# Block distance, linear attention and sign-weight FFN: first norm from a quadratic form, unsplit value-key products, a late norm factor and a new order

### What does this kernel compute?

```python
# x: (4, 1, 128, 128); 4 images of 256 tokens, 64 pixels a token; 512 blocks; C = 512; HID = 2048; 16 heads of 32
h = (sq_a[:, :, None] - 2.0 * einsum('bkl,nk->bln', uf, blocks) + sq_b) / 64       # (1024 tokens, 512)
q, k, v = layernorm(h) @ w_qkv.T ; q, k = relu(q), relu(k)                         # per head
vk  = einsum('bhen,bhdn->bhed', pad_ones(v), k)                                    # 33 x 32 per head and image
out = einsum('bhed,bhdn->bhen', vk, q) ; out = out[:32] / (out[32] + 1e-15)
h = h + out @ w_proj.T + b_proj
y = layernorm(h)
hidden = relu(y @ sign(up).T * up_scale) ; h = h + (hidden @ sign(down).T) * down_scale * output_scale
```

### Which lines change?

- The first norm's variance is a quadratic form: S = bc bc^T (`s_sb`, 65 x 66) from the centred blocks, T = S times the tokens' features (8 matmuls), times the features again and summed on VectorE (`prod`, `var1`). h is not needed for it.
- h is made later, in the bank of the projection: two matmuls, then the twelve of the projection, bias included (`bp`, added to the row of squares). ScalarE then copies the sum to `h_sb` with the per-token constant; the statistics of the second norm are read from the bank.
- The value-key and output products take float32 operands in one matmul call each (4 calls for a tile, not 12); q, G, v and VK are no longer split.
- `x2` is only h less its mean; the factor 1/sd of the second norm (`rs2`) is applied after the FFN, in `scale_sums`.
- All engines get a new order, written out by hand up to the FFN; GpSimd does no more low halves of keys, queries or transposes; it splits `w_proj` in four parts after `xa_done`; loads are in a new order, `uf_t` is loaded once; tiles lie at new places in SBUF.
- No part of the first two FFN steps runs ahead for half a chunk ("early up") any more.

```diff
+            pe.wait_ge(bc_done, 1)
+            for t in range(CT):
+                last = mm(ps[0:NF, 3, 0:XW], bc[:, t, 0:NF], bc[:, t, 0:XW], start=(t == 0), stop=(t == CT - 1))
+            last.then_inc(s_done, 1)
...
+            weights(0)
+            for t in range(TT):
+                cols = slice(t % TPC * XW, (t % TPC + 1) * XW)
+                last = mm(ps[:, t // TPC, cols], uc[0:NF, t_cols[t]], s_sb[0:NF, :], start=True, stop=True)
+            weights(1)
+            k_unit(0)
+            k_unit(1)
...
+            k_unit(2)
+            k_unit(3)
+            weights(2)
+            mm(ps[:, 7, :], pick[:], bt[:], start=True, stop=True).then_inc(hp_done, 1)
+            for i in range(4):
+                pe.wait_ge(kl_done, i + 1)
+                q_unit(i)
+            pe.wait_ge(xa_done, 1)
+            key_sums(0)
+            key_sums(1)
...
-                    for g in range(CT):
-                        for j, (a, b) in enumerate(three):
-                            last = mm(o[:, g // 2, g % 2, :], gs[a][0:XW, i % 2, g_cols[g]], vs[b][0:XW, g, :],
-                                      start=(j == 0), stop=(j == 2))
+                for g in range(CT):
+                    last = mm(o[:, g, :], g_sb[0:XW, b % 2, g_cols[g]], v[0:XW, g].rearrange("p h e -> p (h e)"),
+                              start=True, stop=True)
...
-                        for j, (a, b) in enumerate(three):
-                            last = mm(o[:, g // 2, g % 2, :], qs[i // TPC][a][:, g, (i % TPC) * P:(i % TPC + 1) * P],
-                                      vks[b][:, b_i % 2, g, :], start=(j == 0), stop=(j == 2))
+                    last = mm(o[:, g, :], q_sb[:, t // TPC, g, t_cols[t % TPC]], vk[:, t // TPB % 2, g, :],
+                              start=True, stop=True)
...
+            def proj_unit(t):
+                bank = proj_bank[t]
+                mm(ps[:, bank, :], u1[:, t_cols[t]], ha[:], start=True, stop=False)
+                mm(ps[:, bank, :], u2[0:ONE + 1, t_cols[t]], hb[0:ONE + 1, :], start=False, stop=False)
+                pe.wait_ge(atl_done, t + 1)
+                for g in range(CT):
+                    for j, (x, y) in enumerate(three):
+                        last = mm(ps[:, bank, :], ats[x][:, t % 2, g, :], wps[y][:, g, :],
+                                  start=False, stop=(g == CT - 1 and j == 2))
...
+            def norm2(t):
+                chain(nc.vector.bn_stats(st2[:, t, :], ps[:, bank, :]))
+                nc.vector.bn_aggr(mv2[:, t, :], st2[:, t, :]).then_inc(mv2_done, 1)
+                nc.vector.tensor_scalar(x2[:, t % 2, :], ps[:, bank, :], mv2[:, t, 0:1], None,
+                                        ALU.subtract).then_inc(x2_done, 1)
...
+            dve.wait_ge(t_done, 2)
+                last = nc.vector.tensor_tensor(
+                    prod[:, rows, 0:NF], ps[:, half, 0:TPC * XW].rearrange("p (t f) -> p t f", t=TPC)[:, :, 0:NF],
+                    xu[:, rows, 0:NF], ALU.mult).then_inc(tmul_done, 1)
+            chain(nc.vector.reduce_sum(var1[:], prod[:, :, 0:NF], mybir.AxisListType.X))
+            nc.vector.tensor_scalar(ve1[:], var1[:], 1.0 / C, 0.0, ALU.mult, ALU.max).then_inc(ve1_done, 1)
...
-                nc.vector.tensor_tensor(sums_of(t), ps[:, acc_bank[chunk][i], :], ds_b[:],
-                                        ALU.mult).then_inc(mul_done, 1)
+                nc.vector.scalar_tensor_tensor(sums_of(t), ps[:, acc_bank[chunk][i], :], rs2[:, t:t + 1], ds_b[:],
+                                               op0=ALU.mult, op1=ALU.mult).then_inc(mul_done, 1)
```

More of the change, by code:

```diff
@@ L20 @@
 NH = P // HD
-G1 = P + NH
+HE = HD + 1
+G1 = NH * HE
 BIAS, ONE = 64, 96
-XW = ONE + 2
+NF = PIX + 1
+XW = NF + 1
 HALF = 0.5
@@ L156, in vit_tower @@
[L156 to L169, removed]
-        ffn = [("up", 0), ("up", 1)] + [(kind, s + (kind == "up") * 2) for s in range(10) for kind in ("down", "up")]
-        for step, more in zip(ffn, side + [[]]):
-            order += [step] + more
-            pe_order += [step] + more
@@ L174, in vit_tower @@
[L174 to L189, removed]
-            return (tc_done, by_pool.index(key) + 1) if key in by_pool else low_half(key)
@@ new lines, in vit_tower @@
+        v_step = sem("v_step")
+        side = [[("VK", 3), ("q", 7)]]
+        for t in range(TPC, TT):
+            side += [[("out", t)], [("aT", t)], [("proj", t)], [], [("xT", t)]]
+        ffn = [("up", 0), ("up", 1)] + [(kind, s + (kind == "up") * 2) for s in range(10) for kind in ("down", "up")]
+        steps = [key for step, more in zip(ffn, side + [[]]) for key in [step] + more]
+        k_bank = (2, 3, 0, 1, 2, 3, 4, 5)
+        q_bank = (2, 3, 0, 1, 6, 7, 0, 1)
+        g_bank = (4, 5, 2, 3)
@@ L197, in vit_tower @@
+        at_bank = (4, 5, 4, 4, 6, 6, 6, 6)
+        xt_bank = (5, 5, 4, 5, 6, 6, 6, 6)
+        proj_bank = (6, 7, 6, 7, 7, 7, 7, 7)
+        out_bank = (0, 2, 0, 2, 6, 6, 6, 6)
+        acc_bank = ((2, 3, 4, 5), (6, 7, 2, 3))
         g_cols = [slice(g * P, (g + 1) * P) for g in range(CT)]
+        t_cols = [slice(t * P, (t + 1) * P) for t in range(TT)]
         x2t = [(x2t0_hi, x2t0_lo), (x2t1_hi, x2t1_lo)]
         three = [(0, 0), (0, 1), (1, 0)]
-        qs, vs, gs, vks, wps, ats, xas, ks = (((q0_hi, q0_lo), (q1_hi, q1_lo)), (v_hi, v_lo), (g_hi, g_lo),
-                                              (vk_hi, vk_lo), (wp_hi, wp_lo), (at_hi, at_lo), (xa_hi, xa_lo),
-                                              (k_hi, k_lo))
@@ L204, in is_k @@
[L204 to L228 removed]
+        wps, ats, xas, ks = (wp_hi, wp_lo), (at_hi, at_lo), (xa_hi, xa_lo), (k_hi, k_lo)
@@ L231, in vit_tower, with by_group, x2t_at @@
+        def two_banks(first):
+            return ps[:, first:first + 2, :].rearrange("p a (g c) -> p (a g) c", g=2)[:, :, 0:G1]
+        def by_group(bank):
+            return ps[:, bank, :].rearrange("p (g c) -> p g c", g=CT)
+        def x2t_at(t, part):
+            return x2t[t // TPC][part][:, :, t_cols[t % TPC]]
         last_hi, last_lo = (half[:, 0].rearrange("p g c -> p (g c)") for half in ats)
@@ L242, in _, with load_w @@
             w_v = w_qkv.rearrange("(t p) c -> p t c", p=P)
+            def load_w(i, half):
+                rows, cols = slice(2 * half, 2 * half + 2), slice((C, 0, 2 * C)[i], (C, 0, 2 * C)[i] + C)
+                sp.dma_start(w_sb[:, rows, cols], w_v[:, rows, cols]).then_inc(ld_w[2 * i + half], 16)
             sp.dma_start(blk[:], blocks.rearrange("(t p) j -> p t j", p=P)).then_inc(ld_blk, 16)
+            load_w(0, 0)
+            load_w(0, 1)
+            sp.dma_start(uf_raw[0:PIX, :], uf_t).then_inc(ld_uf, 16)
+            load_w(1, 0)
+            sp.dma_start(uft[:], uf_tok).then_inc(ld_uft, 16)
+            load_w(1, 1)
+            load_w(2, 0)
+            load_w(2, 1)
             sp.dma_start(bt[PIX:P, :], blocks_t).then_inc(ld_sq, 16)
             sp.dma_start(bt[0:PIX, :], blocks_t).then_inc(ld_bt, 16)
-            for i, col in enumerate((C, 0, 2 * C)):
-                for half in range(2):
-                    rows = slice(2 * half, 2 * half + 2)
-                    sp.dma_start(w_sb[:, rows, col:col + C], w_v[:, rows, col:col + C]).then_inc(ld_w[2 * i + half], 16)
-                    if i == 0 and half == 0:
-                        sp.dma_start(uf_raw[0:PIX, :], uf_t).then_inc(ld_uf, 16)
-                        sp.dma_start(uf_raw[PIX:P, :], uf_t).then_inc(ld_uf, 16)
-                if i == 0:
-                    sp.dma_start(uft[:], uf_tok).then_inc(ld_uft, 16)
-            sp.dma_start(bp_b[:], b_proj.to_broadcast([P, C])).then_inc(ld_bp, 16)
+            sp.dma_start(bp[PIX:PIX + 1, :], b_proj).then_inc(ld_bp, 16)
             sp.dma_start(wp_raw[:], w_proj.rearrange("(t p) c -> p t c", p=P)).then_inc(ld_wp, 16)
@@ L415, in _, with high_half @@
[L415 to L422 removed]
+            def high_half(a, cols, bank, hi):
+                copy(a[0:ONE + 1, cols], ps[0:ONE + 1, bank, :], ACT.Copy).then_inc(hi, 1)
@@ L424, in sign_up, with x2_high, root2 @@
+            def x2_high(t):
+                act.wait_ge(xt_done, t + 1)
+                copy(x2t_at(t, 0), by_group(xt_bank[t]), ACT.Copy).then_inc(xth_done, 1)
+            def root2(chunk):
+                act.wait_ge(mv2_done, (chunk + 1) * TPC)
+                cols = slice(chunk * TPC, (chunk + 1) * TPC)
+                nc.scalar.activation(sd2[:, cols], mv2[:, cols, 1], ACT.Sqrt, bias=eps[:]).then_inc(sd2_done, 1)
             def sign_up(step, c):
@@ new lines, in _ @@
+            act.wait_ge(eps_set, 1)
+            nc.scalar.activation(sd1[:], ve1[:], ACT.Sqrt, bias=eps[:]).then_inc(sd1_done, 1)
+            act.wait_ge(m_done, 2)
+            high_half(ma, slice(C, 2 * C), 5, m_hi)
+            act.wait_ge(ld_sq, 16)
+            nc.scalar.activation(bt[PIX:P, :], bt[PIX:P, :], ACT.Square, bias=shift[PIX:P, 1:2]).then_inc(bt_sq, 1)
+            act.wait_ge(m_lo, 2)
+            bias_row(mb, slice(C, 2 * C), 5, m_row)
```

(306 more changed lines are left out.)

700 lines of the change are left out of this document (211 added, 489 removed).

### What does the profiler show before the change?

One profiled execution on the slowest core, in us unless ns is written; L12 is line 12 of the kernel. 1 busy time (PEld: TensorE's weight loads), 2 busy tenths in 40 slices (PEclk: granted clock), 3 DMA queues, 4 the chain that ended last, 5 costly groups with the idle time before them and its releaser, 6 DMA issues.

```text
span 223.0 us, 2821 instructions
## 1 busy us (share of the span) xinstructions
PE 202.3 (91%) x954; PEld 163.4 (73%) x954; DVE 127.5 (57%) x240; ACT 100.8 (45%) x184; POOL 57.8 (26%) x67
## 2 busy tenths in 40 slices
PE   7789607999999859999999999999999999999991
PEld 7355205878988749887888878888888888888870
DVE  6588999576768886652645535332375242423265
ACT  5266404797128316262461626453636353544520
POOL 5274960286325392002020030000054000000022
PEclk9999965999999976999999999999999999999997
DMA  5995099000000199000000000000022000000005
GB/s 146 302 387 178 9 390 356 1 1 0 4 0 0 34 363 368 37 0 0 4 0 0 0 3 0 0 0 0 0 94 94 4 0 0 0 0 0 0 0 188
DMA packets 9115, 16.53 MB, mean 74 GB/s; under 512 B 1296, under 2 KB 1296, under 8 KB 9104
## 3 DMA queue, kind: packets, MB, share of 16 engines
q1 hardware_dynamic: 9104, 16.39, 21.1%
HBM read 14.30 MB, written 2.10 MB: 74 GB/s over the span
## 4 chain that ended last, share of the span: by engine, by line
PE 74%; DVE 14%; ACT 3%; DMA 3%; issue 2%; SPq 2%; POOL 0%; ACTq 0%; POOLq 0%
PE ps L818 27%; PE ps L833 24%; PE ps L952 6%; PE ps L917 4%; PE ps L937 3%; PE ps L878 3%; DMA uft<-uf_tok 3%; DVE t L554 2%; PE ps L894 2%; PE ps L865 1%; DVE t L725 1%; DVE st L601 1%; PE ps L866 1%; DVE x L732 1%; DVE h_sb L765 1%
## 5 line engine op out<-in xcount | busy, mean ns | idle before, releaser
L818 PE MATMUL ps<-x2t_hi,up_sgn 128*128 128x512 f32 (+1 forms) x136 | 53.2, 392 | 0.0
L818 PE MATMUL ps<-x2t_lo,up_sgn 128*128 128x512 f32 (+1 forms) x136 | 52.4, 387 | 0.0
L833 PE MATMUL ps<-dn_sgn,hid_hi 128*128 128x512 f32 x120 | 47.0, 392 | 0.0
L833 PE MATMUL ps<-dn_sgn,hid_lo 128*128 128x512 f32 x120 | 46.7, 389 | 0.0
L634 DVE CAST hid_hi<-hid 128x512 fp32r<-128x512 f32 x31 | 13.9, 448 | 56.8 <-ACT hid L433 56.7
L433 ACT ACTIVATE hid<-ps,us 128x512 f32<-128x512 f32 x32 | 22.0, 688 | 50.7 <-PE ps L818 50.6
L818 PEld LDWEIGHTS ps<-x2t_hi,up_sgn 128*128 128x128 f32 x136 | 27.1, 199 | 4.5
L818 PEld LDWEIGHTS ps<-x2t_lo,up_sgn 128*128 128x128 f32 x136 | 27.0, 199 | 4.6
L378 POOL TENSOR_TENSOR h_sb<-scaled,h_sb 128x512 f32<-128x512 f32 x6 | 7.8, 1329 | 79.6 <-DVE scaled L646 79.6
L833 PEld LDWEIGHTS ps<-dn_sgn,hid_lo 128*128 128x128 f32 x120 | 22.5, 188 | 4.6
L833 PEld LDWEIGHTS ps<-dn_sgn,hid_hi 128*128 128x128 f32 x120 | 22.5, 188 | 4.6
(11 more groups left out here) (158 smaller groups left out, 350.3 us busy)
## 6 DMA issues: line engine op xcount, KB each, us to landing
up_raw<-w_up SPq DMA_DIRECT2D x4, 1024.0 KB, 8.4
w_sb<-w_qkv SPq DMA_DIRECT2D x6, 512.0 KB, 7.6
dn_raw<-w_down SPq DMA_DIRECT2D x2, 1024.0 KB, 7.2
out<-h_sb SPq DMA_DIRECT2D x8, 256.0 KB, 2.0
dn_raw<-w_down SPq DMA_DIRECT2D x1, 1536.0 KB, 13.0
wp_raw<-w_proj SPq DMA_DIRECT2D x1, 1024.0 KB, 11.9
uf_raw<-uf_t SPq DMA_DIRECT2D x2, 256.0 KB, 5.3
dn_raw<-w_down SPq DMA_DIRECT2D x1, 512.0 KB, 3.1
```

Source lines behind the costliest of these rows:

```text
L818: last = mm(ps[:, step % 2, tokens], up_sgn[:, step % 2, t, :], x2t[chunk][part][:, t, tokens], start=(part == 0 and t == 0), stop=(part = ...
L833: last = mm(ps[:, acc_bank[chunk][i], :], half[:, step % 2, i * P:(i + 1) * P], dn_sgn[:, step % 2, :], start=(begin and part == 0), stop= ...
```

### How fast was the old version?

| | |
|---|---|
| median of 3 runs | 222.17 us (221.9 to 224.56) |
| profiled execution, span | 223.0 us |
| TensorE matmul busy | 202.3 us (91%), 954 records |
| TensorE weight load busy | 163.4 us (73%) |
| VectorE busy | 127.5 us (57%), 240 |
| ScalarE busy | 100.8 us (45%), 184 |
| GpSimd busy | 57.8 us (26%), 67 |
| chain that ended last | PE 74%, DVE 14%, ACT 3%, DMA 3% |
| granted TensorE clock, 40 slices of 5.6 us | full, but 0.5 to 0.6 in the sixth and seventh (28 to 39 us), 0.6 in the fifteenth |

### Did it help?

New time over old: 0.9386, so faster.

The kernel after takes 209.75 us (209.42 to 210.01, 4 runs) against 223.37 us (221.9 to 224.9, 4 runs) of the kernel before in the same comparison: a ratio of 0.9386 (95% interval 0.9333 to 0.9439), 13.6 us less. The profiled execution took 209.85 us, its span is 208.0 us; the span before was 223.0 us. In some runs of a kernel the mean granted clock is lower and the time some per cent longer; ratios and intervals leave such runs out, medians and ranges do not.

The account below looks back on a forecast made before the run. TensorE was taken as the bound, busy 91% of the span. 222.2 - 11.1 (first wait) - 5.1 (x2) - 5.4 (records) + 1.4 (quadratic form) = 202, plus 4.5 of stalls: 206.5 us, range 201.5 to 213.5.

Parts of the forecast that it names:

- the first wait: TensorE idle 8.6 us for the first norm, then about 2.5 us lost at half clock; all 11 us taken back.
- The wait for x2: TensorE's 3.6 us wait in the second norm and about 1.5 us of slow clock behind it should mostly go.
- Unsplit products: Value-key and output products in one call each: 48 of 144 matmul records fewer, 5.4 us saved.
- The quadratic form: First norm's variance from the tokens and a 65 x 66 matrix: adds about 1.4 us of TensorE work.
- new stalls: Between features and feed-forward part, VectorE's 27 us in fixed order against TensorE's 30 us: 4.5 us set against the gain.
- The stretch that I feared: Features to feed-forward part: VectorE's order stops TensorE several times, the clock halves, 15 us given back, 222 us.
- The sum: Whole kernel: 222.2 us less the savings plus the quadratic form gives 202, with 4.5 us of stalls 206.5 us.
- the second half clock: Slow clock behind TensorE's wait for x2, about 1.5 us, which should mostly go.

### Why was the prediction right?

**The main cause.** The kernel got faster mainly because GpSimd no longer works beside the small operations of the first norm. In the kernel before, VectorE and GpSimd did this side by side (start us, us, operation):

```profile
22.59 4.09 DVE L554 TENSOR_TENSOR t<-y 128x8 f32<-128x8 f32 x1
26.71 1.18 DVE L555 TENSOR_TENSOR t<-t,ve 128x8 f32<-128x8 f32 x1
27.93 1.19 DVE L556 TENSOR_SCALAR t<-t 128x8 f32<-128x8 f32 x1
29.15 1.18 DVE L557 TENSOR_TENSOR rs<-y,t 128x8 f32<-128x8 f32 x1
30.36 1.18 DVE L613 TENSOR_TENSOR rr<-rs 128x8 f32<-128x8 f32 x1
```

```profile
22.13 4.52 POOL L343 TENSOR_TENSOR wp_lo<-wp_raw,wp_hi 128x2048 fp32r<-128x2048 f32 x1
26.61 4.91 POOL L349 TENSOR_TENSOR h_sb<-h_sb,bp_b 128x512 f32<-128x512 f32 x4
```

With the old norm, the old factor and the old order, and only GpSimd's work moved (the split of the projection weights behind the features, the bias ahead of the first transpose), the kernel took 213.84 us, a ratio of 0.9577 to the kernel before (0.9499 to 0.9656), of the whole change's 0.9386: 4.2 of 6.1%. The five small operations took 0.17 us each, and TensorE's wait of 8.6 us, with the half clock behind it, was gone. The old norm then ended at 22.4 us, still 4.7 us later than in the kernel after (17.7 us), and TensorE did not wait for it. The other way round, one GpSimd operation of 2.38 us put beside the first norm of the kernel after held one small operation for 1.94 us and made TensorE wait 2.6 us. No run has the quadratic form with GpSimd's work left in its old place, so what the form would have given by itself is not shown.

**The second cause** is the unsplit products: 96 records of 0.112 us where there were 144. Putting the records back into the kernel after cost 3.7 us. The old kernel with GpSimd moved and one call a product, low halves left out of the sum, took 208.91 us (0.9345), no more than the kernel after. So these two are enough for the measured change, and the quadratic form, the late factor and the new order together show no net gain over a moved GpSimd: what they save they also spend, on 2.2 us of new matmuls and on waits in the feed-forward part. That is shown for the sum only, not for each of them.

Point by point:

- *TensorE bounds it, count its waits and its work.* Right: of the 15.0 us between the profiled spans (223.0 and 208.0) 8.9 are idle time, 3.2 (5.4 less 2.2) records, and about 5.0 the clock; 2.1 us went the other way, in other matmuls and after the last one.
- *All 11 us of the first wait and its half clock come back.* Right in size (8.6 and about 2.2). The prediction named two grounds, the shorter need of the quadratic form and GpSimd's later start; the moved GpSimd alone gave 9.5 us by the ratio (4.2% of 224 us), 10.4 by the medians, so the second ground is enough. The Trainium skill, page "SBUF — State Buffer", section "Who interferes with whom", says that a VectorE instruction with two SBUF inputs, or in a two-port mode such as `tensor_scalar` can enter, contends with a GpSimd instruction that reads SBUF, and that one with a single SBUF input outside those modes does not. The traces agree: the held ones are products of two SBUF tiles and a scalar form (1.19 us), while in the kernel after the low halves of k, with one input in PSUM, kept to 0.68 us beside GpSimd's split of the weights.
- *The wait for x2 (3.6 us) and its slow clock (1.5 us) go too, because of the late factor.* They went, and were worth more: the stretch at half clock cost about 2.8 us. The ground is doubtful. In the old order with the old factor the wait fell from 3.6 to 1.9 us, and its longer part from 2.7 to 1.0, in the run where two norm operations were not held by GpSimd (0.16 us each for 1.14 and 1.22), so there most of it was GpSimd again. With the factor put back into the new order TensorE waits 12.8 us for x2 in the longest of four runs, so in that order the late factor is a condition and not a gain of its own.
- *Unsplit products save 5.4 us.* The records cost what was forecast (a tile 0.90 us for 1.34), and the kernel gains 3.7 us of it; of the rest, 1.2 us are waits for ScalarE and VectorE (0.9 and 0.8 us, less a new one of 0.5) that three calls a product cover.
- *The quadratic form costs 1.4 us.* It takes 2.2 us: the 16 records of the 66-column products lie 0.11 us apart, like those of 132 columns.
- *4.5 us of new stalls, between the features and the feed-forward part, by VectorE's order.* The size was good, the place was not: TensorE idles 5.1 us between 20 and 125 us, but only 1.1 us of it ahead of the first feed-forward step at 59 us. From there on it is 4.0 us, before pieces of the second chunk and the steps beside them: 1.4 us for q from ScalarE, 2.7 us for results of VectorE. The stretch that I feared runs at full clock.
- *The sum, 206.5 us.* Measured 209.75, 3.25 us more, of which 1.2 are the kernel before itself (223.37 us in this comparison, 222.2 in the sum). The gain forecast was 15.7 us; the profiled spans show 15.0 and the medians 13.6. That it is so near is in part luck: the quadratic form was put 0.8 us too low and the new stalls 0.6, and 2.1 us of longer matmuls and a longer end were not foreseen, but the second half clock was put 1.3 us too low and 1.8 us less idle time at the start was not in the sum.

### What carries over to other kernels?

Before a chain of tiny VectorE operations is redesigned, look at how long one takes: 128 x 8 elements in 1.2 or 4.1 us means that it waits for GpSimd, and moving GpSimd's bulk work out of the way may give most of what new mathematics would (here 4.2 of 6.1%, with the split moved 7 us and the bias 15 us). Add back or move one thing alone to see which of several simultaneous changes pays. When TensorE is the bound, fewer records pay only as far as other engines keep up, so read the waits again after each cut.

### What did the hardware show?

- Operations held by GpSimd take one GpSimd operation each. While four 128 x 512 additions ran back to back (4.91 us), the four VectorE operations of 128 x 8 took 1.18, 1.19, 1.18 and 1.18 us, one for each; behind the 4.52 us subtraction the one took 4.09 us. A chain of dependent small operations thus pays for every GpSimd operation beside it.
- At full clock a float32 matmul is two records, 0.43 us apart for 512 columns and 0.112 us for 132. An fp32r record takes 0.23 us for 512 columns but 0.112 us for 132, as much as one of the two of float32. So at 132 columns an unsplit float32 product (0.22 us) costs less than the three of a split (0.34 us), while at 512 columns it costs more (0.86 against 0.69 us). The Trainium skill, page "FP8 and Floating Point Precision", section "TensorE Precision Notes", counts four passes for true FP32. Four passes of the length of an fp32r record would be a factor of four (an estimate from that page); the traces have 3.7 at 512 columns (0.86 against 0.23 us), but only two at 132.
- After TensorE had been idle from 26.1 to 34.6 us in the kernel before, it worked at the lower level (clock 0.50 of full, 1.2 GHz), 0.43 us a record of 512 columns; the 2.6 us wait of the experiment with the GpSimd operation in the norm was followed by the same 0.43 us for the eight records behind it. The waits of 1.0 us and less in the kernel after had no such effect.
- Whether the clock is low behind a wait of 2.7 us is not settled by the wait. TensorE waited 2.7 us for x2, with the same matmuls before and behind, in three profiles: in the kernel before the records behind it were at the lower level from the first (0.213 us apart for 256 columns), with GpSimd's work moved all of them were at the full one (0.12 us), and with the second bias moved too the first ten were at the full level and the next at the lower.
